# First group of a dense stage taken into the drain of the attention before it

## The edit

In the drain before L0F, L1F, L2F and L2M, the first group is normalised and transposed at step 16 (before: 17, and after the last step for L2M), into bank 3, which held scores, in place of bank 4 (7 for L2M). At step 17, between the last two outputs, TensorE runs the first product of L0F, two of the four wide chunks of L1F, or the first two of the 15 chunks of L2M; L2F has none. The waits of ScalarE and TensorE for the whole stream ahead of L2M are gone, and the chunk code of L2M becomes a function.

```diff
-                    src = PS[:, 7 if k in (L2M, L3A) else 4, :]
+                    src = PS[:, 3 if k in (L0F, L1F, L2F, L2M) and g == 0 else 7 if k in (L2M, L3A) else 4, :]
...
-                if k == L2M:
-                    act.wait_ge(x_ready, x_after(k - 1))
...
-                    if t == NPAIR + 1 and (k + 1 in FFN or k + 1 == L2F):
-                        norm_ffn(k + 1, 0)
-                    if t == NPAIR + 4 and k + 1 == L2M:
-                        norm_mixture(0)
+                    if t == NPAIR:
+                        if k + 1 == L2M:
+                            norm_mixture(0)
+                        else:
+                            norm_ffn(k + 1, 0)
...
-            def wide_l1f(g):
-
-                for c in range(4):
+            def wide_l1f(g, cs=range(4)):
+
+                pe.wait_ge(t_sb, turned(L1F, g))
+                for c in cs:
                     pe.matmul(PS[:, c, :], w("W1T", c), yTF[:, g % 2, :], start=True, stop=False)
 
             def start(k):
 
-                if k == L2M:
-                    turn(k, 0, yf_tile)
                 if k == L0F:
-                    rank_l0f(0)
                     hidden_l0f(0)
                 elif k == L1F:
                     lora_l1f(0)
-                    wide_l1f(0)
+                    wide_l1f(0, range(2, 4))
...
                 def between(t):
-                    if t == NPAIR + 1 and (k + 1 in FFN or k + 1 == L2F):
-                        turn(k + 1, 0, yf_tile, bank=4)
+                    if t == NPAIR:
+                        turn(k + 1, 0, yf_tile, bank=3)
+                    if t == NPAIR + 1:
+                        if k + 1 == L0F:
+                            rank_l0f(0)
+                        elif k + 1 == L1F:
+                            wide_l1f(0, range(0, 2))
+                        elif k + 1 == L2M:
+                            pe.wait_ge(t_sb, turned(L2M, 0))
+                            for n in range(2):
+                                mixture_chunk(0, n)
...
-                    for n, (name, c, _) in enumerate(MOE_CHUNKS):
...
+                    for n in range(NCH):
+                        if g > 0 or n >= 2:
+                            mixture_chunk(g, n)
...
-                if k == L2M:
-                    pe.wait_ge(x_ready, x_after(k - 1))
-                if k == L0F:
-                    pe.wait_ge(dma_rest, 16 * 13)
```

More of the change, by code:

```diff
@@ L1714, in pairs, with mixture_chunk @@
                     pe.wait_ge(row_sb, 1)
+                    pe.wait_ge(dma_rest, 16 * 13)
                     pe.matmul(PS[:, 7, 0:2 * P], ones[0:1, :], ROWS[:, 0:2 * D], start=True, stop=True).then_inc(row_ps, 1)
                 def between(t):
-                    if t == NPAIR + 1 and (k + 1 in FFN or k + 1 == L2F):
-                        turn(k + 1, 0, yf_tile, bank=4)
-                pipelined([(0, scores), (2, values), (1, probs), (3, output)], between)
+                    if t == NPAIR:
[9 more added lines that the diff above has]
+                                mixture_chunk(0, n)
+                pipelined([(0, scores), (2, values), (1, probs), (3, output)], between)
+            def mixture_chunk(g, n):
+                name, c, _ = MOE_CHUNKS[n]
+                if n >= 4:
+                    if MOE_CHUNKS[n - 4][2] is None:
+                        pe.wait_ge(h_mul, 2 * g + 1 + MOE_CHUNKS[n - 4][1])
+                    else:
+                        pe.wait_ge(h_sb, H_SB[L2M] + NACT * g + acts_through(n - 4))
+                if name in MOE_IN:
+                    ins_, last = MOE_IN[name]
+                    pe.wait_ge(h_sb, H_SB[L2M] + NACT * g + acts_through(last))
+                    for i, hsrc in enumerate(ins_):
+                        ins = pe.matmul(PS[:, n % 4, :], w(name, 2 * i + c), Hs[:, hsrc, :], start=i == 0,
+                                        stop=i == len(ins_) - 1)
+                else:
+                    ins = pe.matmul(PS[:, n % 4, :], w(name, c), yTF[:, g % 2, :], start=True, stop=True)
+                ins.then_inc(h_ps, 1)
             def group_work(k, g, more):
```

## The program it belongs to

```python
x = x + _L0_xattn_ref(_layernorm(x, axis=-1), ctx_1024, ...)      # 16 heads
x = x + _L0_ffn_ref(_layernorm(x, axis=-1), ...)                  # gelu(x U1 V1 + b1) U2 V2 + b2
x = x + _L1_xattn_ref(_layernorm(x, axis=-1), ctx_1024, ctx_1024, ...)
x = x + _L1_ffn_ref(_layernorm(x, axis=-1), ...)                  # W1, W2, and products of 16 of the tokens
x = x + _L2_xattn_ref(ctx_1024, ctx_1024, _layernorm(x, axis=-1), ...)
x = x + _L2_ffn_ref(_layernorm(x, axis=-1), ...)                  # self-attention, then 4 gated experts, best 2
x = x + _L3_xattn_ref(ctx_1024, _layernorm(x, axis=-1), ...)
x = x + _L3_ffn_ref(_layernorm(x, axis=-1), ...)                  # 8 SwiGLU experts, all summed
```

## Baseline

| | |
|---|---|
| median of 3 runs | 940.7 us (938.18 to 942.39) |
| profiled execution, time | 947.41 us |
| its span on the core | 945.7 us |
| granted TensorE clock, mean | 0.949 |
| busy: TensorE, VectorE, ScalarE, GpSimd | 86%, 67%, 55%, 19% |
| chain that ended last: TensorE, VectorE, issue, ScalarE | 69%, 16%, 8%, 5% |

### Its profile

One profiled execution on the slowest core, in us unless ns is written; L12 is line 12 of the kernel. 1 busy time (PEld: TensorE's weight loads), 2 busy tenths in 40 slices (PEclk: granted clock), 3 DMA queues, 4 the chain that ended last, 5 costly groups with the idle time before them and its releaser, 6 DMA issues.

```text
span 945.7 us, 24462 instructions
## 1 busy us (share of the span) xinstructions
PE 816.0 (86%) x9544; PEld 577.0 (61%) x9544; DVE 635.9 (67%) x1618; ACT 519.2 (55%) x1122; POOL 178.7 (19%) x260
## 2 busy tenths in 40 slices
PE   2789877888898897679889999879799999999998
PEld 1456524564554565446545565546588888888886
DVE  3679846896335798869846453855676766667675
ACT  0366653774223676667645544566466666666664
POOL 4322224232113228322310030300100000000000
PEclk9979999999998899979979999976899999999999
DMA  7200002000001000000010000000000000000001
GB/s 271 90 3 3 3 1 90 3 4 2 1 1 45 3 4 3 1 2 4 4 62 0 1 1 1 1 17 2 1 18 25 25 25 25 25 25 24 18 25 45
DMA packets 8900, 21.37 MB, mean 23 GB/s; under 512 B 1731, under 2 KB 6084, under 8 KB 8422
## 3 DMA queue, kind: packets, MB, share of 16 engines
q1 hardware_dynamic: 7344, 16.28, 5.4%
q10 hardware_dynamic: 1462, 3.76, 1.0%
HBM read 18.98 MB, written 1.05 MB: 21 GB/s over the span
## 4 chain that ended last, share of the span: by engine, by line
PE 69%; DVE 16%; issue 8%; ACT 5%; DMA 1%; ACTq 0%; POOL 0%; DVEq 0%; POOLq 0%
PE PS L1821 9%; PE PS L1822 9%; PE PS L1823 9%; PE PS L1662 4%; PE PS L1813 3%; PE PS L1681 3%; DVE arena L1181 3%; PE PS L1793 3%; PE PS L1796 3%; PE PS L1692 2%; DVE mx L1176 2%; PE PS L1669 2%; PE PS L1593 2%; PE PS L1754 2%; PE PS L1701 2%
## 5 line engine op out<-in xcount | busy, mean ns | idle before, releaser
L1362 DVE TENSOR_TENSOR arena<-arena,PS 128x512 f32<-128x512 f32 x128 | 88.0, 688 | 78.3 <-ACT arena L828 50.6
L835 ACT ACTIVATE HH<-arena 128x512 fp32r<-128x512 f32 x128 | 81.1, 633 | 99.1 <-DVE arena L1362 99.1
L1821 PE MATMUL PS<-XH,EH 128*128 128x512 f32 x256 | 100.5, 393 | 4.5 <-DVE XL L982 4.5
L480 POOL TENSOR_TENSOR arena<-KT,hm 128x512 f32<-128x512 f32 x64 | 66.3, 1039 | 179.7 <-PE PS L1669 131.3
L1823 PE MATMUL PS<-XH,EL 128*128 128x512 f32 x256 | 100.1, 391 | 0.0
L1822 PE MATMUL PS<-XL,EH 128*128 128x512 f32 x256 | 100.1, 391 | 0.0
L1176 DVE TENSOR_REDUCE mx<-PS 128x16 f32<-128x1024 f32 x64 | 78.3, 1224 | 31.1 <-PE PS L1669 27.0
L591 ACT ACTIVATE arena<-PS,mx 128x64 f32<-128x64 f32 x256 | 59.3, 314 | 72.1 <-DVE mx L1176 72.1
L1353 DVE TENSOR_TENSOR HL<-arena,HH 128x512 fp32r<-128x512 f32 x128 | 87.6, 684 | 0.1
L828 ACT ACTIVATE arena<-PS 128x512 f32<-128x512 f32 x128 | 74.9, 585 | 3.5 <-PE PS L1823 3.0
L1681 PE MATMUL PS<-ident,arena 128*128 128x128 f32 x512 | 74.6, 291 | 1.8 <-ACT arena L604 1.0
(11 more groups left out here) (301 smaller groups left out, 1613.7 us busy)
## 6 DMA issues: line engine op xcount, KB each, us to landing
ctx<-ctx_T_dram SPq DMA_DIRECT2D x12, 512.0 KB, 3.7
EW<-experts_dram SPq DMA_DIRECT2D x32, 192.0 KB, 2.3
W<-pack_dram ACTq DMA_DIRECT2D x1, 2882.0 KB, 14.7
X<-x_dram SPq DMA_DIRECT2D x1, 1024.0 KB, 6.6
arena<-ctx_tok_dram SPq DMA_DIRECT2D x1, 1024.0 KB, 4.7
out_dram<-X SPq DMA_DIRECT2D x4, 256.0 KB, 2.5
W<-pack_dram SPq DMA_DIRECT2D x1, 536.0 KB, 4.0
arena<-mask_qk_dram ACTq DMA_DIRECT2D x1, 512.0 KB
```

The source lines that it names most:

```text
L835: act.activation(HH[:, g, :], Hf[:, g, :], ACT.Copy).then_inc(hh_sb, 1)
L1362: dve.tensor_tensor(Hf[:, g, :], sG[:, g % 2, :], PS[:, 2 + g % 2, :], ALU.mult).then_inc(hf_sb, 1)
L1821: pe.matmul(dst, wh, hi, start=start, stop=False)
```

## Forecast, written ahead of the run

The prediction took one core's chain through TensorE as the bound, with the change acting on four short drains where TensorE waits. Mixture 3.0, low-rank 0.5 and LoRA 1.5 sum to 5.0 us, giving 935.7 us, range 932.5 to 939.5.

## Measured

Change in run time: -0.67%.

The changed kernel takes 935.49 us (median of 20 runs, 931.44 to 944.24), the kernel before 941.72 us (20 runs, 938.18 to 947.60). The ratio is 0.9933 with a 95% interval of 0.9911 to 0.9955: about 6.3 us faster, between 4.2 and 8.4. The two profiled executions differ by more (spans of 930.8 and 945.7 us), because that of before, with 947.41 us, was one of the longest of its kernel; so the traces are compared stretch by stretch. The times go with the granted clock: the shortest of the 20 runs of the changed kernel had a mean of 0.967, the longest 0.951. The ratios in this document leave out runs that took over 1.5% longer than the fastest of their kernel, the medians do not.

What follows compares the result with a forecast made beforehand.

Steps and rivals of the forecast that it cites:

- the GELUs behind the gate: Mixture's head: gate, exponential and table load put these GELUs at about 483.3, 4.8 us sooner; net gain 3.0.
- The later transfer: Mixture's head: the context transfer starts behind the last output, expected 0.8 us later because two first chunks run before it.
- The new wait: Mixture's head: TensorE reaches its need of the GELUs near 481.5, waits some 2 to 3 us, and its clock falls.
- the forecast loss of 1.8: Mixture's head: the clock falling again in TensorE's wait for the GELUs takes back about 1.8 us, leaving net 3.0.
- filled waits: LoRA stage: two wide chunks fill the 0.56 and the turn an earlier wait, saving about 1.2 us of TensorE's time.
- the clock's term: LoRA stage: less half-clock time than before 228.29 may add 0.3 us.
- The last output of the attention: LoRA stage: two wide chunks hold up the last output by 1.1 us, and the row copies still follow it.
- The low-rank stage: Products before 116.72 move up about 1.4 us, but the second group's norm waits for the last averages; about 0.5 remains.
- the head-norm attention: Gains nothing: its output waits for the same reciprocal, and the norm delays one by under 0.1 us.
- The way to no gain: Clock stays at half in the new gate wait, costing 4.5 us; delayed output costs 1 us in two stages: 941.5 us.

## Looking back

### Why the prediction was right, and which of its terms were not

**The main cause.** The kernel became 6.3 us faster (ratio 0.9933) mainly because two stage openings, in which TensorE waited and then worked at half speed, are now closed up; that is what the traces show. The opening of the mixture of experts, from the value products of the next-to-last attention pair to the experts' first down product, went from 22.22 us at a granted clock of 0.77 to 16.87 us at 1.00; that of the LoRA stage went from 14.47 us at 0.88 to 11.85 at 1.00. The opening of the mixture was back at 21.60 us and 0.76 when its part of the change was undone, and that of the LoRA stage at 14.43 us and 0.88 when only the mixture's part was made. The clock is the larger half of it: with the old order kept and unused products put into TensorE's waits, the two openings took 18.10 and 13.11 us, both at 1.00, and the kernel took 937.21 us against 939.96 before (ratio 0.9949). That is 4.12 + 1.36 = 5.48 of the 7.97 us of both; the rest, 1.23 + 1.26, is put down to the new order.

**What bounds the mixture's opening.** The prediction said that the GELUs behind the gate would start 4.8 us sooner, held by the context transfer, the gate and the exponential with its table load. Counted from the same value products, they moved from 20.51 to 15.73 us: 4.78. Before the change the half-speed chunks held them: the gate's input to the exponential was ready at 480.97, and the exponential ran at 486.52, behind a GELU that waited for a chunk. The later transfer was foreseen too (0.8 us; the last output came 0.57 and the context statistics 0.72 later). That this chain sets the end now was shown by putting the two early chunks back behind the last output: the context statistics came 0.62 us sooner, and the opening became 16.24 us, 0.63 shorter, although the chunks then ran at a clock of 0.75.

**The new wait.** The prediction expected TensorE to wait 2 to 3 us for those GELUs, its clock to fall, and 1.8 us to be lost. In the traces this step failed. The wait came, 3.54 us, but the products behind it, up to the next group's turn, took 12.70 us at a clock of 1.00, against 12.60 before. The same two stretches came out at 16.80 and 12.70 us in a second trace, and filling the wait with unused products left them at 16.86 and 12.70. So the traced opening gained 5.35 us, not 3.0. The totals do not settle it for executions without a trace: with the wait filled the kernel took 932.63 us, and 934.98 without, a gain of 0.3 to 5.1 us between the means, in which the forecast loss of 1.8 would fit.

**The LoRA opening.** The prediction gave 1.2 us to filled waits and 0.3 to the clock. Unused products in the waits of the old order gave 1.36, and the new order the other 1.26 of the 2.62. The mechanism held, but the clock's term was more than four times too small. The last output of the attention, forecast 1.1 us later behind two wide chunks, came 0.56 later (6.07 us after the value products in place of 5.51). The product behind the wait for the row copies took 1.13 us in place of 1.58.

**The low-rank stage and the head-norm attention (the self-attention).** For the opening of the low-rank stage 0.5 us was forecast, for that of the self-attention nothing. The first went from 11.85 to 11.35 us: its hidden products start 1.48 us sooner, but the turn of the second group then waits 0.99 us for VectorE's norm, where it did not wait before. The second took 5.84 us in both kernels.

**The sum.** 5.0 us were forecast, from 940.7 to 935.7, and the time came out at 935.49. That close a hit is partly luck. The kernel before, timed again, took 941.72, so the gain is 6.3 us; and the openings together gained 8.47 us in the traces, just above the 4.2 to 8.4 us that the timing allows, so terms too small met a total that shows less than the traces. Where that difference lies is not settled: with the mixture's part alone the total showed 0.7 us (ratio 0.9993, 0.9956 to 1.0031) though its opening gained 5.37 in the trace; with that part undone it showed 5.7 us, where the openings gained 3.70. Read alone, both totals would give the mixture's part less than 1 us, with intervals of some 3 us either way, so its 5.35 us is shown in the traces and not in the totals. No trace shows a stretch in which either part gives time back; what lies outside the four openings varied between 881.4 and 891.3 us over eight traces. The way to no gain was priced at 941.5 us, which its terms do not give: 4.5 us lost in place of 1.8, and 1 us in each of two stages, added to the forecast make 940.4.

**What the skill says beside it.** The Trainium skill, TensorE: Matmul & The Clock Gate, Part 1, says of the array's clock that "the default state is throttled, and activity releases the throttle". The traces agree: half-speed work behind the idle drain (a clock of 0.58 over 7 us), and 1.00 in both openings once unused products filled their waits. The Trainium skill, ScalarE: Activation LUTs, What ACT_TABLE_LOAD costs, gives 1,283 ns for a table load and about 1,380 ns more for a drain. The load agrees (1.28 us), the drain does not show: the load after the exponential starts at 476.43, and the GELU at 477.73.

### What to carry to other kernels

Where one stage drains into the next, look at the granted clock of the next stage's opening and not only at the idle time: a few microseconds of waiting cost another four in half-speed products in the mixture's opening here, and products whose results nobody reads were enough to get those four back. Before moving further work up, ask which chain then ends last: two chunks of products put between the last outputs delayed the transfer that the opening waits for, and cost 0.63 us. In a program whose time varies by several microseconds with its clock between executions, compare the changed stretches in the traces, since totals of ten runs could not tell parts of 3 and 5 us apart here; and keep in mind that a trace is of one execution.

### What was not expected of the hardware

How long TensorE waits does not tell by itself whether its clock falls. After 3.54 us without a product, behind dense chunk products, it went on at 1.00, as it did after 3.42 us in a second trace of the changed kernel; with the two chunks put back, a wait of 0.98 us in the drain was followed by chunks at 0.75 (ten products in 6.23 us), and with the same 0.98 us ahead of unused products they ran at 1.00 (4.54 us). What decides it, no run here shows.
